# The end of one batch's dense stage moved into the next pass of a fused transformer kernel

**Profile.** How to read it: one execution, slowest core, us unless ns; L and a number is a source line. 1 busy time by engine, 2 the same in 40 slices (tenths; PEclk the granted TensorE clock), 3 DMA queues, 4 the chain that set the end, 5 groups by cost and what they waited for, 6 DMA issues and landing times. The chain is left out here.

```text
span 1159.2 us, 12690 instructions
## 1 busy us (share of the span) xinstructions
PE 819.2 (71%) x4478; PEld 481.8 (42%) x4478; DVE 708.9 (61%) x1483; ACT 369.0 (32%) x586; POOL 417.0 (36%) x506
## 2 busy tenths in 40 slices
PE   5165882987969779888897887967698567318910
PEld 2132331444434644533465443423565456206610
DVE  5295024597676578876647897563746984513427
ACT  2002840203853131078221403852041222204502
POOL 2001520103662115467231273563103451444733
PEclk9598996899989989999998999988988779558965
DMA  3695124000011311100131000101052000009875
GB/s 72 198 305 182 37 72 124 1 1 8 35 47 48 100 37 52 43 21 33 61 84 56 1 29 5 38 36 61 18 187 108 1 1 1 19 20 267 158 206 185
DMA packets 75703, 85.71 MB, mean 74 GB/s; under 512 B 15317, under 2 KB 60368, under 8 KB 75636
## 3 DMA queue, kind: packets, MB, share of 16 engines
q1 hardware_dynamic: 66584, 76.98, 21.0%
q0 software_dynamic: 8192, 6.74, 3.1%
q10 hardware_dynamic: 864, 1.18, 0.3%
HBM read 43.10 MB, written 42.92 MB: 74 GB/s over the span
## 5 line engine op out<-in xcount | busy, mean ns | idle before, releaser
L1098 DVE TENSOR_REDUCE negmax<-psum 128x2 f32<-128x256 f32 (+3 forms) x256 | 193.3, 815 | 28.3 <-PE psum L690 26.8
L964 POOL TENSOR_SCALAR_AFFINE_SELECT probs<-probs 128x256 f32<-128x256 f32 x256 | 144.9, 592 | 172.8 <-ACT probs L850 169.8
L850 ACT ACTIVATE probs<-psum 128x1024 f32<-128x1024 f32 x128 | 125.0, 1038 | 217.2 <-PE psum L701 216.5
L688 PE MATMUL psum<-kst,qst 128*128 128x128 bf16 (+3 forms) x512 | 119.3, 306 | 62.7 <-DMA qst<-probs 37.3
L721 PE MATMUL psum<-probs,vaug 128*32 128x512 f32 (+3 forms) x1024 | 85.7, 479 | 25.5 <-POOL probs L964 20.3
L688 PEld LDWEIGHTS psum<-kst,qst 128*128 128x128 bf16 x512 | 50.4, 99 | 124.2 <-issue 55.7
L690 PE MATMUL psum<-causal,identb 128*128 128x128 bf16 x512 | 99.4, 222 | 0.0
L701 PE MATMUL psum<-qst,kst 128*128 128x512 bf16 (+2 forms) x384 | 74.7, 326 | 25.4 <-ACT probs L850 14.6
L947 POOL TENSOR_TENSOR rsB<-veB,mhalf 128x4 f32<-128x4 f32 (+1 forms) x25 | 21.5, 861 | 179.5 <-DVE veB L459 179.5
L1719 POOL DMA_INDIRECT slots_d<-routed,idx x48 | 50.4, 1050 | 55.4 <-DVE idx L2019 42.4
L721 PEld LDWEIGHTS psum<-probs,vaug 128*32 128x32 f32 x1024 | 32.9, 117 | 77.7 <-issue 53.2
(11 more groups left out here) (368 smaller groups left out, 1582.2 us busy)
## 6 DMA issues: line engine op xcount, KB each, us to landing
heads_d<-hout SPq DMA_DIRECT2D x32, 256.0 KB, 2.0
probs<-in_we SPq DMA_DIRECT2D x20, 384.0 KB, 6.1
acc_d<-x SPq DMA_DIRECT2D x3, 2176.0 KB, 17.0
qst<-probs SPq DMA_DIRECT2D x42, 128.0 KB
probs<-acc_d SPq DMA_DIRECT2D x7, 512.0 KB, 8.0
slots_d<-x SPq DMA_DIRECT2D x1, 3468.0 KB, 17.1
big<-slots_d SPq DMA_DIRECT2D x32, 96.4 KB, 5.1
kst<-probs SPq DMA_DIRECT2D x42, 64.0 KB
```

Of the source, the lines that this page charges most:

```text
L688: pe.matmul(psum[:, to, 0:(i + 1) * P], qst[:, j, i * P:(i + 1) * P], kst[:, par, j // 2, 0:(i + 1) * P], start=True, stop=True)
L850: act.activation(probs[:, at + par, 0:OWN], pflat[:, 1024 * par:1024 * par + OWN], ACT.Exp, scale=SCALE).then_inc(*sc_exp.up(1))
L964: pool.affine_select(out=blocks, in_=blocks, compare_op=ALU.is_ge, fill=0.0, base=0, pattern=[[0, 2], [1, P]], channel_multiplier=-1).then ...
L1098: dve.tensor_reduce(negmax[:, i, 2 * j:2 * j + 2], psum[:, to:to + 2, 0:(i + 1) * P], AX.X, ALU.max, negate=True).then_inc(*mx_rd.up(1))
```

**Timings so far.**

| | before |
|---|---|
| time, median of 3 (us) | 1163.35 (1161.65 to 1163.79) |
| profiled execution (us), its span | 1160.95, 1159.2 |
| TensorE matmul busy | 819.2 us, 71% |
| VectorE busy | 708.9 us, 61% |
| ScalarE busy | 369.0 us, 32% |
| GpSimd busy | 417.0 us, 36% |
| mean granted TensorE clock | 0.876 of full speed |

**Task.**

```
x = x + norm(attention(norm(x)))            # 32 query heads, 8 key/value heads, width 8, rope, causal
x = x + norm(swiglu(norm(x)))               # 704 wide, scaled gate, up and down
x = x + norm(rwkv(norm(x)))                 # time mixing (a scan over tokens), then channel mixing, 1024 wide
x = x + norm(experts(norm(x)))

def experts(h):                              # 32 experts, 6 per token, 96 slots per expert
    logits = h @ gate_w.T
    scores = sqrt(softplus(logits))
    top 6 of scores + bias, weights = scores / their sum * 1.5
    token -> slot by rank among the expert's tokens (over all batches, in order; dropped at 96)
    routed = sum over 6 of weight * (silu(xb @ w_gate.T) * (xb @ w_up.T)) @ w_down.T
    shared = clip(silu(h @ sg.T) * (h @ su.T), -10, 10) @ sd.T
    return routed + shared
```

**Patch.** The transposition of the third batch's routed rows, the logits and the shared expert's products leave the last pass and stand in `finish()` as the fills `T4p`, `LGp`, `Sp` and `SDp` among the first half's gate fills. They get tiles of their own: `r1` for the transposed rows, `hA` for the shared hidden values and tanh, `hout` for the output. Four gate fills now stand ahead of `T4p`. VectorE's list is reordered to match: logits and routing start after four gates, and `route_slots(0)` comes after `swiglu_out(0)`. The store of the third batch's shared output moves behind the loads of the first 20 experts in SyncE's list and counts on a semaphore of its own. GpSimd scatters fewer rows ahead of the first norms.

```diff
-            shared = last or doB and not delay
+            shared = last or doB and not delay and not ahead
...
-                    if doB:
+                    if doB and not ahead:
                         transposed(F_T4, 3, routed)
...
-            order = [("T1", 0), ("T1", 1)] + [("GU", g) for g in range(8)] + [("RK", 0), ("DOWN", 0)]
+            hT4 = r1
+            spare = [flat(hA[:])[:, H * i:H * i + H] for i in range(4)]
+            order = [("T1", 0), ("T1", 1)] + [("GU", g) for g in range(4)] + [("T4p", 0), ("T4p", 1), ("GU", 4), ("LGp", 0), ("LGp", 1)]
+            order += [("GU", 5), ("GU", 6), ("Sp", 0), ("Sp", 1), ("GU", 7), ("DOWN", 0), ("RK", 0), ("SDp", 0), ("SDp", 1)]
...  SyncE
                     load_experts(sp, group)
+                store_shared(sp, b - 1, 0)
                 sp.wait_ge(*B_x6.to(2))
...  TensorE
-                for g in range(NI):
+                for g in range(4):
                     gate_up(g)
+                transposed("T4p", 0, routed, B_h.to(0))
+                transposed("T4p", 1, routed, B_h.to(0))
+                gate_up(4)
+                logits("LGp", 0, hT4)
+                logits("LGp", 1, hT4)
+                gate_up(5)
                 pe.wait_ge(*B_hT.to(2))
-                for g in range(NI, 8):
-                    gate_up(g)
+                gate_up(6)
+                shared_gate_up("Sp", 0, hT4)
+                shared_gate_up("Sp", 1, hT4)
+                gate_up(7)
+                down(0)
                 ranks(0)
-                down(0)
+                for h in range(2):
+                    shared_down("SDp", h, flat(hA[:])[:, 0:T].rearrange("p (o t) -> p o t", o=1), 0)
...  ScalarE
+                for g in range(4):
+                    gate_tanh(g)
+                transposed("T4p", 0)
+                transposed("T4p", 1)
+                gate_tanh(4)
+                gate_tanh(5)
                 route_exp(0)
-                gate_tanh(0)
+                gate_tanh(6)
+                shared_tanh("Sp", 0, spare[2])
                 route_log(0)
-                gate_tanh(1)
+                shared_tanh("Sp", 1, spare[3])
+                gate_tanh(7)
                 route_root(0)
-                for g in range(2, NG):
+                for h in range(2):
+                    shared_out("SDp", h)
+                for g in range(8, NG):
                     gate_tanh(g)
...  GpSimd
+                dev(1, 0)
                 pool.wait_ge(*C_idx.to(1))
-                put_rows(0, 2)
-                dev(1, 0)
-                put_rows(2, 3)
+                put_rows(0, 1)
                 dev(2, 0)
                 dev(3, 0, True)
-                put_rows(3, 8)
+                put_rows(1, 8)
...  VectorE
-                dve.wait_ge(*B_lg.to(0))
-                route_start(0)
                 gate(0)
-                route_root(0)
-                gate(1)
-                hidden(0)
-                gate(2)
-                hidden(1)
-                route_choose(0)
-                for g in range(3, 8):
+                for g in range(1, 4):
                     gate(g)
                     hidden(g - 1)
+                logits("LGp", 0)
+                logits("LGp", 1)
+                route_start(0)
+                gate(4)
+                hidden(3)
+                gate(5)
+                hidden(4)
+                route_root(0)
+                hidden(5)
+                gate(6)
+                shared_hidden("Sp", 0, spare[0], spare[2])
+                shared_hidden("Sp", 1, spare[1], spare[3])
+                gate(7)
+                hidden(6)
+                route_choose(0)
+                swiglu_out(0)
                 route_slots(0)
-                swiglu_out(0)
                 gate(8)
```

More of the change, by code:

```diff
@@ L410, in transformer @@
         B_sh = sem("B_sh")
-        B_out = sem("B_out")
+        B_out, B_before = sem("B_out"), sem("B_before")
         C_v = sem("C_v")
@@ L934, in _ @@
                             read(F_CR + k, th[:, k, :], ACT.Tanh, 0.5)
-                        transposed(F_T4)
+                        if not ahead:
+                            transposed(F_T4)
                     if shared:
@@ L1394, in finish @@
             for h in range(2):
-                read_off.update({("T1", h): (B_hT, 1 + h), ("T2", h): (B_hT, 3 + h), ("T3", h): (B_hT, 5 + h), ("T4", h): (B_hT, 7 + h),
+                read_off.update({("T1", h): (B_hT, 1 + h), ("T4p", h): (B_hT, 3 + h), ("T2", h): (B_hT, 5 + h),
+                                 ("T3", h): (B_hT, 7 + h), ("T4", h): (B_hT, 9 + h), ("Sp", h): (B_su, 1 + h),
+                                 ("LGp", h): (B_lg, 1 + h), ("SDp", h): (B_sh, 1 + h),
                                  ("DOWN", h): (B_down, 1 + h), ("K", h): (B_kc, 1 + h), ("V", h): (B_vc, 1 + h),
                                  ("R", h): (B_rt, 1 + h), ("WO", h): (B_wo, 1 + h), ("CR", h): (B_crt, 1 + h),
-                                 ("CV", h): (B_cv, 1 + h), ("S", h): (B_su, 1 + h), ("LG", h): (B_lg, 1 + h), ("SD", h): (B_sh, 1 + h)})
+                                 ("CV", h): (B_cv, 1 + h), ("S", h): (B_su, 3 + h), ("LG", h): (B_lg, 3 + h), ("SD", h): (B_sh, 3 + h)})
             def made(*name):
@@ L1429, in _, with store_shared @@
             def _(sp):
+                def store_shared(sp, of, n):
+                    for h in range(2):
+                        sp.wait_ge(*B_sh.to(n + h + 1))
+                        sp.dma_start(d["acc"][0][of * T + H * h:of * T + H * h + H].rearrange("(j p) c -> p j c", p=P),
+                                     hout[:, h, :].rearrange("p (j c) -> p j c", c=C)).then_inc(*(B_out if n else B_before).up(16))
                 sp.wait_ge(*A_done.to(0))
@@ L1432, in _ @@
                     load_experts(sp, group)
+                store_shared(sp, b - 1, 0)
                 sp.wait_ge(*B_x6.to(2))
                 sp.dma_start(d["x6"][b * NT:(b + 1) * NT].rearrange("j p c -> p j c"), x3[:]).then_inc(*B_out.up(16))
[L1435 to L1438, removed]
+                store_shared(sp, b, 2)
+                sp.wait_ge(*B_before.to(32))
                 sp.wait_ge(*B_out.to(48))
@@ L1449, in fill @@
                     elif n >= 6:
-                        pe.wait_ge(*B_lg.to(0))
-                        pe.wait_ge(*B_sh.to(0))
+                        pe.wait_ge(*B_cv.to(0))
                     return fbank(*name)
@@ L1526, in channel_values, with logits @@
                     tokens("CV", h, big, wcv, NF, tiles=range(j, j + 1))
-                def logits(h):
-                    pe.wait_ge(*B_hT.to(7 + h))
-                    tokens("LG", h, hT, wrt, NC, width=E)
+                def logits(stage, h, src):
+                    pe.wait_ge(*B_hT.to((9 if stage == "LG" else 3) + h))
+                    tokens(stage, h, src, wrt, NC, width=E)
                 def ranks(k):
@@ L1540, in ranks, with shared_gate_up, shared_down @@
                               skip_group_check=True).then_inc(*B_mm.up(1))
-                def shared_gate_up(h):
-                    to = fill("S", h)
+                def shared_gate_up(stage, h, src):
+                    to = fill(stage, h)
                     for up, w in enumerate((wsg, wsu)):
                         for k in range(NC):
-                            ins = pe.matmul(to[:, H * up:H * up + H], w[:, k, :], hT[:, k, cols(h)], start=(k == 0), stop=(k == NC - 1))
+                            ins = pe.matmul(to[:, H * up:H * up + H], w[:, k, :], src[:, k, cols(h)], start=(k == 0), stop=(k == NC - 1))
                     ins.then_inc(*B_mm.up(1))
-                def shared_down(h):
-                    pe.wait_ge(*B_si.to(h + 1))
-                    tokens("SD", h, wkv[3][:, 0:1, :], wsd[:].rearrange("p (o c) -> p o c", o=1), 1)
+                def shared_down(stage, h, src, n):
+                    pe.wait_ge(*B_si.to(n + h + 1))
+                    tokens(stage, h, src, wsd[:].rearrange("p (o c) -> p o c", o=1), 1)
                 hT = hBT[:, :, 1:T + 1]
@@ L1583, in _ @@
                 channel_values(1, 1)
-                logits(0)
+                logits("LG", 0, hT)
                 ranks(1)
                 transposed("T4", 1, routed, B_h.to(6))
-                logits(1)
-                shared_gate_up(0)
-                shared_gate_up(1)
+                logits("LG", 1, hT)
+                shared_gate_up("S", 0, hT)
+                shared_gate_up("S", 1, hT)
                 ranks(2)
-                shared_down(0)
-                shared_down(1)
+                for h in range(2):
+                    shared_down("SD", h, wkv[3][:, 0:1, :], 2)
             @block.scalar
@@ L1599, in transposed @@
                     to, src = hBT[:, :, 1 + H * h:1 + H * h + H], halves(stage, h)
+                    if stage == "T4p":
+                        to = hT4[:, :, cols(h)]
                     if w is None:
@@ L1651, in route_root, with shared_tanh, shared_out @@
```

(65 more changed lines are left out.)

**Estimate beforehand.** A chain of hand-overs, not throughput, was taken to bound the stretch; removing two VectorE waits brings the ninth gate to 869 instead of 881.7, so about 12.8 us reach the end: 1150.5 us, range 1145.5 to 1156.5.

**After the run.** The kernel now needs 1.0% less time.

| | before | changed |
|---|---|---|
| time, median of 4 (us) | 1163.34 (1161.65 to 1163.79) | 1151.74 (1148.1 to 1152.71) |
| ratio, 95% interval | | 0.9898 (0.9879 to 0.9918) |
| profiled execution, its span (us) | 1160.95, 1159.2 | 1151.8, 1150.0 |
| end of the third batch's rows, from the span's start | 840.1 | 845.4 |
| from there to the ninth gate (us) | 41.6 | 26.15 |

The kernel is 11.6 us faster. The last two rows measure the stretch that the change touches from one event inside the trace to another, so they leave out what the code ahead of it did in that execution. "Start of the experts" is GpSimd's first instruction of that stage. In the kernel before, the third batch's rows end with the first of these lines (839.38 + 0.73), and the experts start with the second; the third line is their start in the changed kernel.

The account below looks back on a forecast made before the run.

Parts of the forecast that it names:

- a chain of hand-overs: Between the third batch's rows and the ninth gate, hand-overs between engines were to bound, with nothing bound by throughput.
- Two waits go: VectorE's 7.16 us for transposed rows and first shared product, and 5.08 us for the shared output's store, both vanish.
- The filled idle stretch: Fourth batch's transposition and four gate fills fit into TensorE's idle stretch before 840, which had lasted 9.50 us.
- The sum: TensorE's list from 840.2 totals 22.6 us; down product ends near 863, or 865 with waits, instead of 879.2.
- The first gate: VectorE's first gate waits only for an earlier store and starts by 843.5 at the latest, instead of 857.2.
- The ninth: Ninth gate at 869 instead of 881.7, with the 2.8 us slot computation now ahead of it on VectorE.
- What reaches the end: Order behind the ninth gate is unchanged and later stages wait for it, so about 12.8 us reach the end.
- The other side: Earlier store lands only after 20 experts' loads: first gate near 861, ninth near 883, time 1165 us.

**Why the prediction was right.**

**What bounds.** The prediction said that a chain of hand-overs bounds the stretch between the third batch's rows and the second gate half, not an engine's throughput. That held, and it is the main cause of the outcome: from the end of the rows to the ninth gate 41.6 us became 26.15 us, with the same VectorE work in it (19.4 and 19.7 us), because the engines have the fourth batch's gate fills and gates to do while rows, copies, logits, logarithm and root go from engine to engine. It holds up to routing's logarithm; behind that VectorE is busy for 12.85 of the 13.91 us that are left to the ninth gate and waits for nobody, so there its own list is the bound. With the third batch's shared output only moved to a tile and a semaphore of its own, and the order left as it was, the stretch stayed at 41.7 us and the time at 1163.71 us (ratio 1.0003): the store's wait was worth nothing by itself, because the first gate then waited 4.88 us for its tanh instead of 5.08 for the store.

**Two waits go.** The prediction took both VectorE's 7.16 us and its 5.08 us as waits that the change removes. As a count that is right, but only the order removes them. With the four gate fills ahead and the tiles of their own, but the third batch's shared products and logits in one block ahead of the fifth gate fill, the stretch was 31.0 us, so that part carries 10.6 us; the four fills and the tiles were not tried apart. The spreading among the later gate fills carries the other 4.8; without it VectorE waited 3.32 us for the tanh of the fifth gate, which TensorE filled only behind the block, and 2.06 us for that of the seventh, which stood behind routing's logarithm and root and their table loads on ScalarE. The Trainium skill, ScalarE: Activation LUTs, section What ACT_TABLE_LOAD costs, gives about 1.28 us for a load and about 1.38 us more for draining; the traces differ, with loads of 1.28 us and no drain to be seen (in the changed kernel an operation ends at 855.89, the load runs from 855.91 to 857.19, and the next operation starts at 857.21). GpSimd's new order was not tried alone; none of VectorE's waits in the changed kernel's stretch is for GpSimd.

**The filled idle stretch.** The prediction let the fourth batch's transposition and four gate fills run in the 9.5 us in which TensorE waited for the rows. They ran there, and TensorE then waited 1.2 us.

**The sum.** TensorE's list behind the rows was put at 22.6 us, 25 with waits, up to the end of the down product; it measured 20.3 (845.4 to 865.7). (Its gain up to there, 879.2 less 863 to 865, is 14 to 16 us, not the 14 to 15 it names.) The term that was mis-sized is the down product, 7.7 us taken from the kernel before: it took 6.03. The transposition, 2.0, took 1.09. Both were read where TensorE ran below full clock. Before, the transposition followed 9.50 us of idle time and was granted 0.50 of full clock, that is 1.2 GHz; in the changed kernel it followed 1.20 us and was granted 1.00, that is 2.4 GHz. Before, the down product followed 2.66 us of idle time and was granted 0.78 on average: 1.00 in its first 0.9 us, 0.50 from 873.5 to 875.5, and 1.00 again from 876.5. In the changed kernel it followed 0.72 us and was granted 1.00 throughout. Little of this reached the ninth gate: VectorE came to the down product 1.2 us after its end, so by these rows a product of 7.67 us would have cost some 0.4 us (an estimate). Leaving out the third batch's shared expert shows the same from the other side: 2.54 us of idle time came back ahead of the down product, it was granted 0.81 and took 7.4 us, and 5.4 us less work on TensorE, 3.45 of them ahead of the down product, brought the ninth gate only 1.3 us forward. The Trainium skill, TensorE: Matmul & The Clock Gate, Part 1, section What's actually happening, says that the throttled state is the default and activity releases it; the transposition's two rows agree (0.50 behind 9.50 us of idle time, 1.00 behind 1.20).

**The first gate and the ninth.** The first gate was expected 3.4 us behind the rows at the latest and came after 0.56, since the store that releases it was issued 2.8 us ahead of their end. The ninth was expected 28.9 us behind them, with the slot computation now ahead of it; it came at 26.15. So 15.5 us were won there and not 12.8. The down product had ended 20.3 us behind the rows, not 22.6 to 25; what follows it took 5.85 us, 1.2 of them VectorE's coming late to it.

**What reaches the end.** The prediction let all of the gain pass to the end, because the order behind is unchanged. 1.7 us do not pass: from the ninth gate to the start of the experts both profiles of the changed kernel have 162.0 and 162.1 us, the kernel before 160.3. 1.0 of them is the second down product, 8.46 us at a granted clock of 0.70, where it had 7.45 at 0.80; another 0.4 is a later product, channel mixing's keys, 9.83 us at 0.72 where it had 9.46 at 0.75. Without the third batch's shared expert both were back (7.45 and 9.45 us), and the stretch from the ninth gate to the experts was 160.2 us. The rest was not traced. From rows to experts 201.9 us became 188.2, a gain of 13.7, the same in both profiles within 0.1 us. The measured gain, 11.6 us in the first runs and 14.5 in a second set of runs of the same two kernels, lies on both sides of it; the code ahead, which the change does not touch, ended between 838.6 and 846.4 us in six profiles. That the forecast of 1150.5 us lies so near both (1151.74 and 1147.81) is partly luck: it put 2.7 us too little on the stretch and 1.7 us too much on what passes to the experts, and the code ahead varies by more than either.

**The other side.** That the first gate's store might land only behind the loads of 20 experts, which now start right after it, did not happen: it released the gate 3.36 us after its issue, as the other store had done before (3.4). The trace of the kernel before had already spoken against it: there too the loads were issued right behind the store that released the gate, which was issued at 853.86.

```profile
854.27 6.24 SPq L262 DMA_DIRECT2D probs<-in_we  x10
```

**What to carry to other kernels.**

Where the profile shows one wait behind another in a chain of hand-overs, taking away the one that ended last may show only the next: ask what would have released the engine otherwise, and how much sooner. Independent work, put between the links of the chain with tiles of its own, can fill all of them at once. Here it also kept TensorE at its full clock over the stretch (granted 1.00 instead of 0.85), so that durations read in the idle chain were too long for the filled one; the second half's down product, behind the stretch, got slower. Where the code ahead varies by more than the effect, measure from an event inside the trace to another.

**What was not expected.**

The same 24 matmuls of the down product took 6.03 to 8.46 us, at granted clocks from 1.00 down to 0.70, and the idle time just ahead does not tell the length by itself. Behind 3.72 us of idle time the second half's transposition took 1.11 us and its down product 8.46; without the third batch's shared expert, behind 4.58 us, it took 0.66 and 7.45. What decides where the slow part falls stays open.

The expert loads run beside the first down product at 381 GB/s (DMA share 0.98; 289 and 0.75 before) without a visible cost to TensorE, which had its 6.03 us there.
